# Routed results added into X in DRAM by serialised indirect sends, gates carried with the fetched rows

### Which function is being tuned?

```python
def ffn(h):                                   # h = layernorm(x)
    probs = softmax(h @ gate_W.T)
    top_v, top_i = top_k(probs, 2)            # gates[t, e] = top_v, else 0
    g = silu(einsum('td,edf->etf', h, w1_e)); u = einsum('td,edf->etf', h, w3_e)
    routed = einsum('te,etd->td', gates, einsum('etf,efd->etd', g * u, w2_e))
    shared = einsum(...) / 8                  # the same form with the shared weights
    return 0.5 * shared + 0.5 * routed
x = x + 0.5 * ffn(layernorm(x))
x = x + attn(layernorm(x))                    # cumulative sums over 256 tokens, swiglu
x = x + 0.5 * ffn(layernorm(x))
```

### What does the change do?

Each result row is now scaled by its gate on VectorE, and the indirect send adds it into a DRAM copy of X (`summed` in the first layer, `out` in the second). A send waits until the one before has landed. The gates of a token stand as 8 more columns behind its row in `tokens`, so `tokens` is stored when the gates are known. X is stored to that DRAM copy before the first send, and after the first layer's last send it is loaded back into SBUF. The loops of the attention stage are written out.

```diff
+ROW = D + E
+RING = 3
+SEND_LAG = RING + 1
-        tokens = nc.dram_tensor("tokens", [NT, D], fp32, kind="Internal").ap()
-        results = nc.dram_tensor("results", [(TOPK * TILES + TILES_R) * P, D], fp32, kind="Internal").ap()
+        tokens = nc.dram_tensor("tokens", [NT, ROW], fp32, kind="Internal").ap()
+        summed = nc.dram_tensor("summed", [NT + P, D], fp32, kind="Internal").ap()
...
             for l in range(2):
-                def keep_tokens(s):
-                    sp.wait_ge(xn_done, s.i + (l * CHUNKS + 1))
...
+                sp.wait_ge(gates_kept, l + 1)
+                for c in range(CHUNKS):
+                    chunk = slice(c * CH, (c + 1) * CH)
                     sp.dma_start(tokens_v[:, chunk, :], XN[:, chunk, :]).then_inc(tokens_out, 16)
+                for c in range(CHUNKS):
+                    sp.wait_ge(sh_added, CHUNKS * l + c + 1)
+                    chunk = slice(c * CH, (c + 1) * CH)
+                    sp.dma_start(into_v[l][:, chunk, :], X[:, chunk, :]).then_inc(base_out, 16)
+                sp.wait_ge(y_sent, 16 * TILES_R * (l + 1))
+                if l == 0:
                     for c in range(CHUNKS):
                         chunk = slice(c * CH, (c + 1) * CH)
+                        sp.dma_start(X[:, chunk, :], summed_v[:, chunk, :]).then_inc(x_in[c], 16)
...
+                pool.wait_ge(u_full, first_shared[l] + SHARED - 2 * FT)
+                def fetch_rows(g, t):
+                    if g >= RING:
+                        pool.wait_ge(xT_done, GROUPS * l + g - RING + 1)
+                    tile = g * GT + t
+                    pool.indirect_dma_start(
+                        rows[:, g % RING, t, :], None, tokens,
+                        bass.IndirectOffsetOnAxis(ap=source[:, tile:tile + 1], axis=0))\
+                        .then_inc(rows_in[g % RING], 16)
+                def add_results(g, t):
+                    tile = g * GT + t
+                    if g == GROUPS - 1 and t < GT - 1:
+                        pool.wait_ge(y_part, (GT - 1) * l + t + 1)
+                    elif t == 0 or g == GROUPS - 1:
+                        pool.wait_ge(y_done, GROUPS * l + g + 1)
+                    if tile == 0:
+                        pool.wait_ge(base_out, 16 * CHUNKS * (l + 1))
+                    else:
+                        pool.wait_ge(y_sent, 16 * (TILES_R * l + tile))
+                    pool.indirect_dma_start(
+                        into[l], bass.IndirectOffsetOnAxis(ap=target[:, tile:tile + 1], axis=0),
+                        yout[:, g % 2, t, :], None, compute_op=ALU.add).then_inc(y_sent, 16)
+                for g in range(GROUPS + SEND_LAG):
                     for t in range(GT):
+                        if g < GROUPS:
+                            fetch_rows(g, t)
+                        if g >= SEND_LAG:
+                            add_results(g - SEND_LAG, t)
-                pipelined(pool, [(fetch_rows, 0), (send_results, 3)], GROUPS, 2, straight=True)
...
+                route.then(dve.scalar_tensor_tensor(cand[:, :, :], onehot[0][:, :, :], 0.25, wide(top[0][:, :], TE),
+                                                    ALU.mult, ALU.mult))
+                route.then(dve.scalar_tensor_tensor(prob[:, :, :], onehot[1][:, :, :], 0.25, wide(top[1][:, :], TE),
+                                                    ALU.mult, ALU.mult))
+                dve.tensor_tensor(XN[:, :, D:ROW], cand[:, :, :], prob[:, :, :], ALU.add).then_inc(gates_kept, 1)
...
                 def gated_routed(s):
-                    gated(hr[:, s.u % 2, :], s, first_routed[l])
+                    t, par = s.i % GT, s.i // GT % 2
...
+                    if t == 0:
+                        dve.wait_ge(gate_done, GROUPS * l + s.i // GT + 1)
+                    dve.scalar_tensor_tensor(hr[:, s.u % 2, :], silu[:, s.u % 2, :], slot_gates[:, par, t:t + 1],
+                                             psU[:, s.u % 2, :], ALU.mult, ALU.mult).then_inc(h_done, 1)
                 def copy_xT(s):
...
+                    dve.tensor_tensor(gate_terms[:, :, :], rows[:, g % RING, :, D:ROW],
+                                      tile_mask[:, g * GT:(g + 1) * GT, :], ALU.mult).then_inc(gate_link, 1)
...
+                    dve.tensor_reduce(slot_gates[:, par, :], gate_terms[:, :, :], X_AXIS, ALU.add)\
+                       .then_inc(gate_done, 1)
...
                 def copy_y(s):
-                        dve.wait_ge(y_sent[par], 16 * GT * (s.over(2 * GT) + l * GROUPS // 2))
+                        dve.wait_ge(y_sent, 16 * (TILES_R * l + (g - 1) * GT))
...
                 def at_statistics(s):
-                    dve.wait_ge(routed_added, s.i + 1)
+                    dve.wait_ge(x_in[s.i * TB // CH], 32)
...
-                pipelined(dve, [(stages[n], d) for n, d in DVE_STAGES], BATCHES, 2,
+                pipelined(dve, [(stages[n], d) for n, d in DVE_STAGES], BATCHES, 2, straight=True,
```

More of the change, by code:

```diff
@@ L51 @@
 EXPERTS_STEP = [n + 25 for n in TAKEN]
-POOL_CHUNKS = (1, 4)
-POOL_STAGES = [("qkv_rsqrt", 5), ("residual", 5), ("at_rsqrt", 3), ("mean_square", 4), ("add_routed", 1)]
+POOL_STAGES = [("qkv_rsqrt", 5), ("residual", 5), ("at_rsqrt", 3), ("mean_square", 4)]
 DVE_STAGES = [("at_normalise", 4), ("at_aggregate", 3), ("gate_g", 8), ("at_statistics", 2), ("gate_u", 8),
               ("invert", 6), ("scale_q", 6), ("weigh_v", 5), ("attend", 6), ("add_attention", 9)]
-ACT_STAGES = [("tanh_g", 8), ("gate_results", 0), ("denominator", 6), ("copy_yT", 7), ("copy_anT", 4),
+ACT_STAGES = [("tanh_g", 8), ("denominator", 6), ("copy_yT", 7), ("copy_anT", 4),
               ("weights", 5), ("squares", 4)]
@@ L221, in macaron @@
         pos_part = sb("pos_part", [P, 2, TOPK * TILES])
-        gates = sb("gates", [P, TOPK, TILES])
+        gate_terms = sb("gate_terms", [P, GT, E])
+        slot_gates = sb("slot_gates", [P, 2, GT])
         found = sb("found", [P, TILES_R])
@@ L242, in macaron @@
             [(name, [P, TILES, E], fp32) for name in ("logit", "prob", "cand", "onehot0", "onehot1")] +
-            [(name, [P, E, TILES], fp32) for name in ("tot", "cum", "excl", "pick", "need")] +
-            [("tile_cmp", [P, TILES_R, E], fp32)])
+            [(name, [P, E, TILES], fp32) for name in ("tot", "cum", "excl", "pick", "need")])
         xTH = memory["xTH"]
@@ L255, in macaron @@
         need = memory["need"]
-        tile_cmp = memory["tile_cmp"]
         memory = overlaid(
-            [("rows", [P, 2, GT, D], fp32),
-             ("hr", [P, 2, F], fp32),
+            [("hr", [P, 2, F], fp32),
              ("hT", [P, 2, FT, P], fp32),
              ("yout", [P, 2, GT, D], fp32)],
-            [("XN", [P, TILES, D], fp32)])
-        rows = memory["rows"]
+            [("XN", [P, TILES, ROW], fp32)])
         hr = memory["hr"]
@@ L272, in macaron @@
         memory = overlaid(
-            [("Y", [P, 4, TOPK, TB, D], fp32)],
             [("hs", [P, 2, FT, CH * P], fp32),
@@ L280, in macaron @@
              ("pair", [P, DEEP, BATCH, 2, TILES_R], bf16)])
-        Y = memory["Y"]
         hs = memory["hs"]
@@ L301, in macaron @@
              ("ha", [P, 2, TB * P], fp32)],
-            [("YF", [P, TOPK, TILES, D], fp32)],
+            [("rows", [P, RING, GT, ROW], fp32), ("tile_mask", [P, TILES_R, E], fp32),
+             ("tile_cmp", [P, TILES_R, E], fp32)],
             [("XNT", [P, NT], fp32)],
@@ L320, in macaron @@
         XNT = memory["XNT"]
-        YF = memory["YF"]
+        rows = memory["rows"]
+        tile_mask = memory["tile_mask"]
+        tile_cmp = memory["tile_cmp"]
         psG = ps("psG", [P, 2, 512])
@@ L371, in macaron @@
         sh_added = sem("sh_added")
-        rows_in = [sem(f"rows_in{p}") for p in range(2)]
+        rows_in = [sem(f"rows_in{p}") for p in range(RING)]
         xT_psum = sem("xT_psum")
@@ L381, in macaron @@
         y_part = sem("y_part")
[L382 to L394, removed]
+        y_sent = sem("y_sent")
+        gate_link = sem("gate_link")
+        gate_done = sem("gate_done")
+        gates_kept = sem("gates_kept")
+        base_out = sem("base_out")
         at_link = sem("at_link")
@@ L446, in macaron @@
         x_v = x.rearrange("(i p) d -> p i d", p=P)
-        out_v = out.rearrange("(i p) d -> p i d", p=P)
+        out_v = out[0:NT, :].rearrange("(i p) d -> p i d", p=P)
         tokens_v = tokens.rearrange("(i p) d -> p i d", p=P)
-        results_v = results[0:TOPK * NT, :].rearrange("(k i p) d -> p k i d", k=TOPK, p=P)
+        summed_v = summed[0:NT, :].rearrange("(i p) d -> p i d", p=P)
+        into = [summed, out]
+        into_v = [summed_v, out_v]
         @block.sync
@@ L463, in _ @@
             for l in range(2):
-                def keep_tokens(s):
-                    sp.wait_ge(xn_done, s.i + (l * CHUNKS + 1))
-                    chunk = bass.ds(s.i * CH, CH)
+                sp.wait_ge(gates_kept, l + 1)
+                for c in range(CHUNKS):
+                    chunk = slice(c * CH, (c + 1) * CH)
```

(103 more changed lines are left out.)

### What does the profiler show before the change?

How to read it: one execution, slowest core, us unless ns; L and a number is a source line. 1 busy time by engine, 2 the same in 40 slices (tenths; PEclk the granted TensorE clock), 3 DMA queues, 4 the chain that set the end, 5 groups by cost and what they waited for, 6 DMA issues and landing times. The chain is left out here.

```text
span 885.0 us, 13176 instructions
## 1 busy us (share of the span) xinstructions
PE 707.2 (80%) x4308; PEld 585.0 (66%) x4308; DVE 454.3 (51%) x1108; ACT 341.2 (39%) x889; POOL 439.5 (50%) x508
## 2 busy tenths in 40 slices
PE   4968888988988889917876689999998888888940
PEld 3747667776767768804654477778876777767840
DVE  7697743333332333328999837764343332333427
ACT  3614623333332333448864252642333332333410
POOL 6790052655656555459886250013555655556333
PEclk9999998999999999969999999999999999999975
DMA  9500010111111112031101000001111111111127
GB/s 324 207 1 1 1 34 19 45 34 39 39 36 46 36 37 36 27 104 48 42 20 36 25 24 1 1 10 27 36 38 37 45 34 42 37 35 44 30 79 230
DMA packets 45149, 44.02 MB, mean 50 GB/s; under 512 B 6048, under 2 KB 39840, under 8 KB 44704
## 3 DMA queue, kind: packets, MB, share of 16 engines
q1 hardware_dynamic: 31648, 22.22, 7.9%
q0 software_dynamic: 9216, 18.89, 7.7%
q10 hardware_dynamic: 4224, 2.10, 0.8%
HBM read 27.46 MB, written 15.73 MB: 49 GB/s over the span
## 5 line engine op out<-in xcount | busy, mean ns | idle before, releaser
L706 DVE TENSOR_TENSOR hr<-silu,psU 128x512 f32<-128x512 f32 x144 | 98.8, 686 | 260.2 <-ACT silu L1109 139.2
L594 POOL DMA_INDIRECT results<-yout,target x144 | 141.1, 980 | 180.1 <-DVE yout L911 143.0
L577 POOL DMA_INDIRECT rows<-tokens,source x144 | 138.4, 961 | 184.6 <-DVE source L858 118.1
L1109 ACT ACTIVATE silu<-psG 128x512 f32<-128x512 f32 x144 | 86.3, 599 | 218.4 <-PE psG L1198 154.4
L1347 PE MATMUL psY<-W,hT 128*128 x1120 | 153.4, 280 | 16.7 <-issue 15.2
L1347 PEld LDWEIGHTS psY<-W,hT 128*128 128x128 f32 x1120 | 136.7, 192 | 28.4 <-issue 27.6
L1102 ACT ACTIVATE hT<-psH 128x512 f32<-128x512 f32 x144 | 85.8, 596 | 110.9 <-PE psH L1330 64.5
L1330 PE MATMUL psH<-ident,hr 128*128 128x128 f32 x576 | 88.3, 276 | 31.8 <-DVE hr L706 30.9
L1330 PEld LDWEIGHTS psH<-ident,hr 128*128 128x128 f32 x576 | 69.6, 141 | 59.4 <-DVE hr L706 43.2
L1196 PE MATMUL psG<-W13H,xTH 128*128 x144 | 69.6, 483 | 6.5 <-DVE X L718 6.5
L706 DVE TENSOR_TENSOR hs<-silu,psU 128x512 f32<-128x512 f32 x64 | 43.7, 687 | 48.7 <-ACT silu L1061 23.4
(11 more groups left out here) (175 smaller groups left out, 1269.8 us busy)
## 6 DMA issues: line engine op xcount, KB each, us to landing
W<-w_e SPq DMA_DIRECT2D x3, 2048.0 KB, 13.7
tokens<-XN SPq DMA_DIRECT2D x16, 256.0 KB, 3.1
Y<-results SPq DMA_DIRECT2D x32, 128.0 KB, 2.2
YF<-results SPq DMA_DIRECT2D x16, 256.0 KB, 4.9
rows<-tokens,source POOLq DMA_INDIRECT x144
results<-yout,target POOLq DMA_INDIRECT x144
X<-x SPq DMA_DIRECT2D x8, 256.0 KB, 5.4
out<-X ACTq DMA_DIRECT2D x8, 256.0 KB, 2.3
```

What stands on the lines that cost most here:

```text
L577: pool.indirect_dma_start(rows[:, s.u, t, :], None, tokens, bass.IndirectOffsetOnAxis(ap=source[:, tile:tile + 1], axis=0))\
L594: pool.indirect_dma_start(results, bass.IndirectOffsetOnAxis(ap=target[:, tile:tile + 1], axis=0), yout[:, s.u, t, :], None).then_inc(y_se ...
L706: dve.tensor_tensor(hidden, silu[:, s.u % 2, :], psU[:, s.u % 2, :], ALU.mult).then_inc(h_done, 1)
L1109: act.activation(silu[:, s.u % 2, :], psG[:, s.u % 2, :], ACT.Silu).then_inc(silu_done, 1)
```

### How long did it take before?

| | before |
|---|---|
| median of 3 runs | 889.55 us (886.37 to 896.37) |
| profiled execution: time, span | 886.75 us, 885.0 us |
| granted TensorE clock, mean | 0.961 |
| busy: TensorE, VectorE, ScalarE, GpSimd | 80%, 51%, 39%, 50% |
| VectorE busy in 420 to 480 us (attention) | 58.63 us of 60 |
| GpSimd, ScalarE busy in 420 to 480 us | 49.59 us, 39.63 us |
| TensorE busy in 190 to 350 us (routed, first layer) | 139.40 us of 160 |
| TensorE busy in 860 to 885 us | 0 |

### What happened to the run time?

Run time went up by 8.0%.

The changed kernel takes 961.57 us (957.71 to 965.39, 10 runs) against 890.57 us measured beside it (886.37 to 896.37): a ratio of 1.080, 95% interval 1.076 to 1.083. It is slower by 8%. A run more than 1.5% above the fastest of its kernel counts as slow and is left out of the ratios; here these are three of the ten runs of one kernel further down (four chains and plain sends), whose median is 882.6 us without them.

The account below looks back on a forecast made before the run. It took the routed mid-stage to stay at 3.46 us a tile, with serial sends at 3.0 us hidden, and VectorE to bound attention. Changes of -16.5, +8.7, -5 and +3 summed to -10: 879 us, range 864 to 950.

Parts of the forecast that it names:

- 3.46 us a tile: Middle of the routed stage: the earlier kernel's pace, 13.84 us per four tiles, taken to stay unchanged.
- The price of an adding send: Routed stage sends: a plain send lands in median 2.5 us, adding puts on 0.5, so 3.0 us, under 3.46.
- The fetch does fit into the wait: GpSimd, routed stage: fetch fits the landing wait; send period is the larger of two issues, 2.54 us, and the landing.
- the sign of the sum: Whole kernel: changes sum to -10 us, so faster; over 1% faster 0.46, within 1% 0.15, over 1% slower 0.39.
- The way to the other side: Routed stages: an adding send takes 4.0 us, longer than a tile; +78 us and longer ends, near 965 us.
- The ends of the layers: Ends of both routed stages, eight sends in series: second layer -16.5 us, first layer's first statistics +8.7 us.
- The load of X before them: End of the first layer, after its last send: loading X takes about 3 us before the first statistics.
- Attention and routing: Attention -5 us from less GpSimd and ScalarE work and no loop; routing on VectorE and later token store +3.

Follow-up runs that it names:

- four chains and plain sends: Changed kernel with sends writing instead of adding, into four DRAM tensors, each waiting only for the send four before: 885.49 us, 882.6 without slow runs, ratio 0.992.

### Why was the prediction wrong?

The main cause of the outcome is the series of adding sends: each waits until the one before has landed, so a send follows the one before after 3.77 to 3.84 us in the mean, while the kernel before needed 3.46 us a tile in mid-stage. From first to last send the two routed stages take 272 and 268 us instead of 227 and 226, +87 us of a total of +74. It is the two together. With the sends spread over four DRAM tensors, so that a send waits only for the fourth before it (three of the tensors are not read back), the kernel took 833.9 us; with the wait kept but plain writes in place of the adds, 891.7 us; with both edits 882.6 us; with neither 961.6 us.

- **The price of an adding send: the step that failed.** The prediction let a plain send land in 2.5 us, put 0.5 us on that for the add, got 3.0 us and so found room under the 3.46 us of a tile. No row bore either term. The 2.0/2.5/5.3 us that it read as landings of sends are those of SyncE's 48 loads from `results`; for indirect sends the trace gives none. Issues of the kernel before, with the median time to landing at the end where there is one:

```profile
Y<-results SPq DMA_DIRECT2D x32, 128.0 KB, 2.2
YF<-results SPq DMA_DIRECT2D x16, 256.0 KB, 4.9
results<-yout,target POOLq DMA_INDIRECT x144
```

That plain sends in series, without fetches between them, do follow each other every 2.50 us was luck. Adding ones follow every 3.60 us. The wait behind the issue grew by 0.51 us (1.54 to 2.05), about what was put on. The term that was missing is the issue itself: GpSimd needs 1.55 us for an adding send against 0.96. Such a send makes 144 packets instead of 32; that the packets cost the time is likely, but no run shows it apart. The fetch does fit into the wait, as the prediction said (about 3.6 us with one or without), but each group's first send comes after some 4.0 us, so the mean is 3.8 us. That is above 3.46 us, and the sign of the sum turns.

- **The way to the other side was named, and its number was in part luck.** The prediction said that at 4.0 us a send the time would be near 965 us. The sends took 3.8 us and the time was 961.6 us. Worked out from its own terms, 3.8 us gives only about 941 us: 879 + 2 x 72 x (3.8 - 3.46) + 2 x 8 x (3.8 - 3.0). Missing there are the 11 us at the starts of the routed stages (below) and sends that fall behind: twelve of them, not eight, are still to go when the last but one group's copy is made (first layer: copy at 391.7 us, sends from 392.3 to 433.8).
- **The ends of the layers.** The prediction put the end 16.5 us earlier in the second layer, since the loads, the gated adds and the output stores are gone and eight sends in series come instead. Counted from the last send, the tail shrank by 20.6 us, but the sends run late by then: the last result copy of the second layer is at 927.6 us and the last send is issued at 949.5 us. In the first layer it put the first statistics of attention 8.7 us later; they came at 439.9 us instead of 387.3, for the same reason. The load of X before them, put at 3 us, took 2.9.
- **Attention and routing were right.** Attention was put at -5 us; from its first statistics to its last add it went from 119.3 to 114.4 us, and the shared experts behind it kept their time within half a microsecond. The later tokens and added routing work were put at +3 us, and the first fetch moved from 117.5 to 120.8 us; the table of sources is ready 3.4 us later.
- **Not foreseen: the start of the routed stages.** From first fetch to first send it takes 5.9 and 5.4 us longer. In the first layer VectorE stands still there for 13.8 us, where it was 8.2, and ScalarE too. With the third and fourth group's fetches held back the first layer's stretch fell by 6.0 us and the second's did not, and the whole took 954.0 us. What causes it isn't settled.
- **Not foreseen: 3.46 us a tile was no floor.** The prediction took that pace of the kernel before as given. With the sends spread over four tensors, still adding, a group of four takes 11.36 us at first, 2.84 a tile, where the kernel before took 13.84; TensorE is then busy without a gap, and after nine groups GpSimd's issues, 3.19 us for a tile's fetch and send, hold the copies to 12.7 us a group. In the kernel before, and with plain sends in place of the adds, ScalarE and VectorE start some instructions of each group late with no releaser on the core. In mid-stage these starts are gone with adding sends, with the wait and without. So adding costs 70 us where sends go in series (891.7 to 961.6) and saves 49 us where they don't (882.6 to 833.9).

That the wait can't simply be dropped is stated in the Trainium skill, DMA: Bandwidth & Descriptors, section Rules for kernel authors: an accumulating DMA reads its destination and writes it later, so another write to the same bytes that lands in between is lost. No run here lets two adds meet on one row, so none shows it.

The same page of the Trainium skill, section Anatomy of one DMA, gives a DMA a fixed cost of about 2.0 us, mostly the receipt from memory. The plain sends in series agree roughly, at 2.50 us from issue to issue; an added cost for accumulation that page of the Trainium skill doesn't state, and here it is 1.10 us.

### What carries over to other kernels?

When transfers are put in series, their price is the issue and the wait behind it, once per transfer. It has to be measured with the operation that is really sent and then held against the time of a tile: half a microsecond either way decided the sign here. A landing time in a row must be checked for which transfers it counts. If an accumulation must be serialised, give it several destinations, so that several chains run side by side and only the final read has to add them up (neither that read nor clearing the further tensors was timed here). And a tile's period in a tuned kernel is not proof that the busiest engine sets it: TensorE was busy 139.4 of 160 us at 13.84 us a group, and without the late starts it made a group in 11.36.

### What did the runs show of the hardware?

An adding indirect send of 128 rows of 512 bytes costs GpSimd 1.55 to 1.59 us and 144 packets, a plain one 0.96 to 0.99 us and 32 packets. With adds there are 128 more packets under 2 KB for each send than with plain writes in their place (49568 in all against 31136) and 16 fewer of 2 to 8 KB: an adding send has a packet for each row of 512 bytes, a plain one puts eight rows into one (64 KB in 16 packets, and 16 small ones). In series, without fetches, they follow at 3.60 and 2.50 us.

With up to four adding sends in flight, one every 3.19 us, GpSimd's gap between two issues stayed at 0.30 us: no landing held it up.

Where GpSimd issues plain sends and fetches back to back, one transfer per 1.27 us, ScalarE and VectorE start some instructions late, and the trace names no releaser on the core: 2.5 us per group of four tiles (13.9 against 11.36). Four plain sends back to back without fetches leave a group at 11.31 us. The runs show what it comes with, not the mechanism.
